# Part of a turned matrix's stores moved from the turning into the neighbour search, in a graph network of two layers

**Trace summary.** How to read it: one execution, slowest core, us unless ns; L and a number is a source line. 1 busy time by engine, 2 the same in 40 slices (tenths; PEclk the granted TensorE clock), 3 DMA queues, 4 the chain that set the end, 5 groups by cost and what they waited for, 6 DMA issues and landing times.

```text
span 1476.0 us, 16637 instructions
## 1 busy us (share of the span) xinstructions
PE 1216.4 (82%) x5630; PEld 943.6 (64%) x5630; DVE 1159.6 (79%) x1092; ACT 906.8 (61%) x1025; POOL 215.6 (15%) x270
## 2 busy tenths in 40 slices
PE   2666676777899798898887569788999999997977
PEld 2555565656688665555544457667778888886866
DVE  3446765677788679999999958678888888896967
ACT  1554565567777544434445558677787877775755
POOL 0000000000000001011111386577720000000000
PEclk9768888898999899999999789899999999999989
DMA  8999899988887200000000768787859999697973
GB/s 314 422 411 383 356 360 354 346 336 314 324 335 277 90 0 0 0 14 0 14 0 14 278 269 327 265 329 269 312 190 354 381 365 375 256 355 289 388 283 137
DMA packets 56384, 372.23 MB, mean 252 GB/s; under 512 B 5904, under 2 KB 14864, under 8 KB 34320
## 3 DMA queue, kind: packets, MB, share of 16 engines
q1 hardware_dynamic: 34640, 291.91, 51.9%
q10 hardware_dynamic: 17600, 71.31, 11.8%
q0 software_dynamic: 4096, 8.40, 1.7%
HBM read 300.29 MB, written 71.30 MB: 252 GB/s over the span
## 4 chain that ended last, share of the span: by engine, by line
PE 27%; DVE 13%; issue 10%; POOL 6%; DMA 4%; ACT 4%; DVEq 0%; ACTq 0%; POOLq 0%
PE ps L435 8%; PE ps L430 8%; PE ps L431 7%; DVE top_val L923 7%; POOL work L1120 6%; DVE top_idx L926 2%; DMA out_x<-tmp_c 2%; DMA work<-scaled_rows,near_idx 2%; DVE low L864 1%; ACT work L766 1%; ACT high L646 1%; ACT stream L700 1%; PE ps L518 1%; PE ps L519 1%; PE ps L520 1%
## 5 line engine op out<-in xcount | busy, mean ns | idle before, releaser
L864 DVE TENSOR_TENSOR low<-stream,high 128x1024 fp32r<-128x1024 f32 x384 | 456.0, 1220 | 66.2 <-ACT high L646 34.3
L646 ACT ACTIVATE high<-stream 128x1024 fp32r<-128x1024 f32 x384 | 400.4, 1057 | 120.1 <-PE ps L435 108.4
L430 PE MATMUL ps<-high,op_hi 128*128 128x512 f32 x768 | 309.1, 403 | 38.3 <-ACT high L646 38.0
L431 PE MATMUL ps<-high,op_lo 128*128 128x512 f32 x768 | 303.3, 395 | 0.0
L435 PE MATMUL ps<-low,op_hi 128*128 128x512 f32 x768 | 242.6, 398 | 33.5 <-DVE low L864 33.5
L405 PE MATMUL ps<-ident,stream 128*128 128x128 f32 x1024 | 157.6, 313 | 70.9 <-ACT work L621 49.0
L621 ACT ACTIVATE work<-ps 128x1024 f32<-128x1024 f32 x128 | 130.4, 1019 | 129.7 <-DMA adjT<-work 115.3
L700 ACT ACTIVATE stream<-ps 128x2048 f32<-128x2048 f32 x64 | 118.3, 1878 | 148.0 <-DVE top_idx L926 108.0
L405 PEld LDWEIGHTS ps<-ident,stream 128*128 128x128 f32 x1024 | 142.6, 164 | 88.4 <-ACT work L621 55.7
L430 PEld LDWEIGHTS ps<-high,op_hi 128*128 128x128 f32 x768 | 146.9, 191 | 71.2 <-ACT high L646 38.3
L435 PEld LDWEIGHTS ps<-low,op_hi 128*128 128x128 f32 x768 | 146.2, 192 | 68.4 <-DVE low L864 38.2
(11 more groups left out here) (109 smaller groups left out, 1217.2 us busy)
## 6 DMA issues: line engine op xcount, KB each, us to landing
stream<-adjT SPq DMA_DIRECT2D x104, 2048.0 KB, 7.9
stream<-in_adj SPq DMA_DIRECT2D x32, 2048.0 KB, 13.9
adjT<-work ACTq DMA_DIRECT2D x64, 1024.0 KB, 8.0
stream<-adjT SPq DMA_DIRECT2D x4, 1024.0 KB, 7.9
scaled_rows<-work ACTq DMA_DIRECT2D x4, 512.0 KB, 3.2
work<-scaled_rows,near_idx POOLq DMA_INDIRECT x128
out_x<-tmp_c ACTq DMA_DIRECT2D x8, 256.0 KB, 3.7
w_sb<-in_L_gnn_W SPq DMA_DIRECT2D x4, 64.0 KB, 3.9
```

The lines of the kernel that those rows point to most:

```text
L430: mm(bank(par), op_hi[op][:, cols], a_hi, start=s == 0 and m == 0, stop=False)
L431: mm(bank(par), op_lo[op][:, cols], a_hi, start=False, stop=False)
L646: act_fn(high[:, s % RING, :], stream[:, UNITS[k][s // SPU], (s % SPU) * SW:(s % SPU + 1) * SW], ACT.Copy).then_inc(high_made, 1)
L864: v.tensor_tensor(low[:, s % RING, :], stream[:, UNITS[k][s // SPU], (s % SPU) * SW:(s % SPU + 1) * SW], high_f[:, s % RING, :], ALU.subtr ...
```

**Timings so far.**

| what | busy us, share of the span |
|---|---|
| TensorE matmuls | 1216.4 (82%) |
| VectorE | 1159.6 (79%) |
| ScalarE | 906.8 (61%) |
| MAX8 of the search, 32 of 4414 ns | 141.2 |
| FIND_INDEX8 of the search, 32 of 4419 ns | 141.4 |
| ScalarE copies of the Gram rows, 64 of 1878 ns | 118.3 |
| ScalarE copies to `work`, 128 of 1019 ns | 130.4, idle before them 129.7, of which 115.3 behind the stores of `adjT` |
| DMA over the span | 372.23 MB, 252 GB/s |

**Reference program.**

```python
def lap_mul(A, x):
    d = 1.0 / jnp.sqrt(jnp.sum(A, axis=-1))
    return d[:, None] * (A @ (d[:, None] * x))

z = leaky_relu(lap_mul(A, x) @ W1 + b1, 0.1)
d2 = sq[:, None] + sq[None, :] - 2.0 * (z @ z.T)      # sq = sum(z * z) by row
S = exp(-sqrt(max(d2, 0) + 1e-10) / 2)
S = where(rank within the row < 4, S, 0)
x = layernorm(x + lap_mul(S + A, x) @ W2 + b2)
h = relu(A @ (x @ W3) + b3)
h = relu(A @ (h @ W4) + b4)
x = layernorm(x + h)
```

**Modification.** 24 of the 64 pieces of the turned matrix (those with `g <= c` except twelve) aren't stored while the matrix is turned: ScalarE makes the high part straight from PSUM, VectorE the low part, and nothing goes to `work` or `adjT`. They are loaded again during the search, three quarters of its row blocks taking one each: TensorE turns a piece in two halves of eight 128 x 128 blocks into banks 6 and 7, ScalarE copies them, and SyncE's queue stores them. The Gram row is computed in three parts of three, three and two banks in the other six banks. `x` is loaded in eight parts, each after its chunk of the matrix, and the weights after the seventh chunk. The wait of VectorE for the store of the output rows goes from step 16 of a chunk to the place in the next one where `tmp_c` is written again. The loads of the first units of the next pass come behind the last of the 24 stores.

```diff
+WITH_LATER = (0, 1, 2, 3, 4, 5)
+LPQ = len(WITH_LATER)
+NLATER = 4 * LPQ
+STORED_EARLY = {5: (1, 4), 6: (0, 2, 4, 6), 7: (0, 1, 3, 4, 6, 7)}
+LATER = [(c, g) for g in range(NGRP) for c in range(g, NC) if g not in STORED_EARLY.get(c, ())]
+STORES = [(c, t) for c in range(NC) for t in range(NGRP) if (c, TURN_GROUPS[c][t]) not in LATER]
+STORE_NO = {ct: w for w, ct in enumerate(STORES)}
+STORED_BY = [[sum(cc <= c and w % 2 == i for w, (cc, _) in enumerate(STORES)) for i in range(2)] for c in range(NC)]
...
+def is_later(n):
+
+    return (n // SUBS, TURN_GROUPS[n // SUBS][n % SUBS // SPG]) in LATER
+
+
+def copied_before(n):
+
+    return sum(not is_later(m) for m in range(n))
...
-            sp.dma_start(xs[:, :, :], x.rearrange("(b p) d -> p b d", p=P)).then_inc(inputs_in, 16)
-            for i, w in enumerate((w1, w2, w3, w4)):
-                sp.dma_start(w_sb[:, i, :], w).then_inc(inputs_in, 16)
-            for i, b in enumerate((b3, b4)):
-                sp.dma_start(b_col[:, i:i + 1], b.rearrange("(p a) -> p a", a=1)).then_inc(inputs_in, 16)
-            sp.dma_start(b1_all[:, :], b1.partition_broadcast(P)).then_inc(inputs_in, 16)
-            sp.dma_start(b2_all[:, :], b2.partition_broadcast(P)).then_inc(inputs_in, 16)
-
+            def load_x(c):
+                sp.dma_start(xs[:, c * RB:(c + 1) * RB, :], x[c * CW:(c + 1) * CW, :].rearrange("(b p) d -> p b d", p=P)
+                             ).then_inc(x_in[c], 16)
...
+                load_x(c)
+                if c == WEIGHTS_AT:
+                    load_weights()
...
+            def load_later(n):
+                c, grp = LATER[n]
+                src = adj[c * CW:(c + 1) * CW, grp * CW:(grp + 1) * CW].rearrange("(r p) j -> p r j", p=P)
+                sp.dma_start(later_in[:, n % 2, :].rearrange("p (r j) -> p r j", r=RB), src
+                             ).then_inc(later_loaded[n % 2], 16)
+
+            def store_later(n):
+                c, grp = LATER[n]
+                sp.wait_ge(later_copied, 2 * n + 2 + LATER_FREE)
+                sp.dma_start(adjT[c, :, grp * GW:(grp + 1) * GW], later_out[:, n % 2, :]
+                             ).then_inc(later_stored[n % 2], 16)
+
+            sp.wait_ge(high_made, REST_SPLIT[0 - NU])
+            sp.wait_ge(low_made, REST_SPLIT[0 - NU])
+            for n in range(2):
+                load_later(n)
+            for n in range(NLATER):
+                if n + 2 < NLATER:
+
+                    sp.wait_ge(later_turned, 2 * n + 2)
+                    load_later(n + 2)
+                store_later(n)
+
+            sp.wait_ge(later_turned, 2 * NLATER)
+            for i in range(2):
+                sp.wait_ge(later_stored[i], 16 * (NLATER // 2))
...
+            def turn_later(k, i, half):
+
+                if half == 0:
+                    pe.wait_ge(later_loaded[i % 2], 16 * (LPQ // 2) * k + 16 * (i // 2 + 1))
+
+                pe.wait_ge(later_copied, 2 * LPQ * k + (2 * i + half + LATER_FREE))
+                for m in range(2):
+                    for r in range(RB):
+                        at = r * CW + (2 * half + m) * P
+                        last = nc.tensor.transpose(ps[:, 6 + m, r * P:(r + 1) * P], later_in[:, i % 2, at:at + P],
+                                                   ident[:, :])
+                last.then_inc(later_turned, 1)
+
+            with pe.Fori(0, NB // QB) as k:
+                for ib in range(QB):
+                    par = ib % 2
+                    pe.wait_ge(gram_l_made, QB * k + (ib + 1))
                     g_hi, g_lo = high[:, par, 0:P], high[:, par, P:2 * P]
-                    for j in range(NC):
-                        if j % (NC // 2) == 0:
-
-                            pe.wait_ge(gram_out, 4 * k + (2 * par + j // (NC // 2) + 1))
-                        cols = slice(j * CW, (j + 1) * CW)
-                        mm(ps[:, j, :], g_hi, op_hi[1][:, cols], start=True, stop=False)
-                        mm(ps[:, j, :], g_lo, op_hi[1][:, cols], start=False, stop=False)
-                        mm(ps[:, j, :], g_hi, op_lo[1][:, cols], start=False, stop=False)
-                        last = mm(ps[:, j, :], pick[:, :], sq_row[:, cols], start=False, stop=True)
-                        if j % (NC // 2) == NC // 2 - 1:
-                            last.then_inc(gram_ready, 1)
-            pe.wait_ge(gram_out, 2 * NB + FREE)
+                    for t, (j0, j1) in enumerate(PIECES):
+                        slot = (3 * ib + t) % 2 * 3
+
+                        pe.wait_ge(gram_out, 3 * QB * k + (3 * ib + t + 1))
+                        for j in range(j0, j1):
+                            acc = ps[:, slot + j - j0, :]
+                            cols = slice(j * CW, (j + 1) * CW)
+                            mm(acc, g_hi, op_hi[1][:, cols], start=True, stop=False)
+                            mm(acc, g_lo, op_hi[1][:, cols], start=False, stop=False)
+                            mm(acc, g_hi, op_lo[1][:, cols], start=False, stop=False)
+                            last = mm(acc, pick[:, :], sq_row[:, cols], start=False, stop=True)
+                        last.then_inc(gram_ready, 1)
+                        if t < 2 and ib in WITH_LATER:
+                            turn_later(k, WITH_LATER.index(ib), t)
...
+                    if is_later(n):
                         m = EARLY_AT[c][s]
+                        act.wait_ge(turned, n + 1)
                         if m >= RING:
                             act.wait_ge(sub_used, m - RING + 1)
-                        act_fn(high[:, m % RING, :], buf, ACT.Copy).then_inc(high_made, 1)
+                        act_fn(high[:, m % RING, :].rearrange("p (m i) -> p m i", m=SB), turned_now, ACT.Copy
+                               ).then_inc(high_made, 1)
...
+                        w = STORE_NO[c, grp]
+                        if s % SPG == 0 and w >= 2:
+
+                            act.wait_ge(turned_stored[w % 2], 16 * (w // 2))
+                            cc, tt = STORES[w - 2]
+                            if SPG * tt in EARLY_AT[cc]:
+                                act.wait_ge(low_made, EARLY_AT[cc][SPG * tt + SPG - 1] + 1)
...
+            def copy_later(g, i, half):
+
+                if half == 0 and not (isinstance(g, int) and i < 2):
+                    act.wait_ge(later_stored[i % 2], 16 * (LPQ // 2) * g + 16 * (i // 2))
+                    fixed(act)
+                act.wait_ge(later_turned, 2 * LPQ * g + (2 * i + half + 1))
+                fixed(act)
+                act_fn(later_out[:, i % 2, half * SW:(half + 1) * SW].rearrange("p (m i) -> p m i", m=2), ps[:, 6:8, :],
+                       ACT.Copy).then_inc(later_copied, 1)
+
             def gram_row(g, i):
 
                 par = i % 2
 
                 act.wait_ge(idx_found, QB * g + (i + 1))
-                for h in range(2):
-                    act.wait_ge(gram_ready, 2 * QB * g + (2 * i + h + 1))
+                for t, (j0, j1) in enumerate(PIECES):
+                    slot = (3 * par + t) % 2 * 3
+                    act.wait_ge(gram_ready, 3 * QB * g + (3 * i + t + 1))
                     fixed(act)
-                    act_fn(rows[:, par, h * HW:(h + 1) * HW].rearrange("p (m i) -> p m i", m=HB),
-                           ps[:, h * HB:(h + 1) * HB, :], ACT.Copy).then_inc(gram_out, 1)
+                    act_fn(rows[:, par, j0 * CW:j1 * CW].rearrange("p (m i) -> p m i", m=j1 - j0),
+                           ps[:, slot:slot + j1 - j0, :], ACT.Copy).then_inc(gram_out, 1)
+                    if t < 2 and i in WITH_LATER:
+                        copy_later(g, WITH_LATER.index(i), t)
...
+                        if is_later(n):
+                            v.tensor_tensor(low[:, m % RING, :].rearrange("p (m i) -> p m i", m=SB),
+                                            ps[:, 2 + n % 3 * SB:2 + (n % 3 + 1) * SB, :],
+                                            high_f[:, m % RING, :].rearrange("p (m i) -> p m i", m=SB), ALU.subtract
+                                            ).then_inc(low_made, 1)
...
+                    if pass3:
+
+                        dve.wait_ge(y_stored, 16 * p + 16)
+                        fixed(dve)
...
-            stages3 = normalise(1, residual2, y_made) | {16: [lambda p, par, c: dve.wait_ge(y_stored, 16 * p + 16)]}
+            stages3 = normalise(1, residual2, y_made)
```

More of the change, by code:

```diff
@@ L124, in run_rest @@
             steps[t - REST_START[o]](o, c)
-def early_before(n):
-    return sum(SUBS * c + s < n for c in range(NC) for s in EARLY_AT[c])
 def units_landed(k, q):
@@ L135, in units_landed @@
     return before + 1 - sum(q in UNITS[m][:KEPT] for m in range(2, k + 1))
+EARLY_NO = {SUBS * c + s: m for c in range(NC) for s, m in EARLY_AT[c].items()}
 def run_stage(stages, s, prev, par):
@@ L197, in build @@
         rows = stream[:, 2:4, :]
+        later_in = stream[:, 0, :].rearrange("p (b n) -> p b n", b=2)
+        later_out = stream[:, 1, :].rearrange("p (b n) -> p b n", b=2)
```

(84 more changed lines are left out.)

10 lines of the change are left out of this document (2 added, 8 removed).

**Forecast.** DMA engines were taken to pace the turning, VectorE the search (TensorE in blocks with a piece), the output-row wait to delay the last pass: 1491 - 64 - 4 + 22 - 16 = 1429 us, 8 times in 10 between 1403 and 1460.

**After the run.** The edit saved 6.9% of the run time.

The changed kernel takes 1385.2 us (median of 4 runs, 1380.97 to 1386.91) against 1489.26 us (median of 4 runs too): a ratio of 0.9313, with a 95% interval from 0.9272 to 0.9355. That is 104 us less, where 62 were forecast, and outside the range (1403 to 1460 us).

A forecast was written before the change was run, and what follows sets the result against it.

The forecast's parts named there:

- the search was to cost 22 us: Search: TensorE, at 9.9 us in 24 row blocks with a piece, exceeds VectorE's 9.0 us; 22 us more.
- the moved wait was to save 16 us: Last pass: the wait for the output rows moves to where the store has long landed; 16 us gone.
- x in parts was to save 4 us: Start of the turning: the first matrix unit no longer queues behind 2 MB; about 4 us saved.
- 64 us for the postponed stores: Turning: 25.2 MB fewer stores at about 360 GB/s are 70 us, of which 64 us were taken as saved.
- off the path: Turning: the 24 pieces also lose a second ScalarE copy, for which no saving was counted.
- the 0.3 us for the joints: Search: joints between six- and two-bank work raise TensorE's block with a piece from 9.6 to 9.9 us.
- ScalarE's copies per block: Search: ScalarE's 3.6 us of copies per block, with about 2 us more, still fit.
- The rival, TensorE losing its full clock in the search: Search: 17.7 us per block in 24 blocks, +209 us, whole 1616 us; no own chance, slower overall had 0.04.

**Why the kernel became faster, and where the prediction failed.**

**The main cause** of the 104 us is the turning of the matrix, 76.9 us shorter. Two things make it up. Postponing 24 of the 64 pieces is worth 65.4 us: the old kernel with nothing changed but x loaded in parts turns its last block at 380.7 us, the new one at 315.3 us; about a third of that (22.9 us) is the bytes of the stores, most of the rest ScalarE's waits for the stores and its second copies. Loading x in parts is worth 11.1 us: with x and the weights put back at the head, the new kernel's turning ends at 326.4 us. Behind that comes the moved wait for the output rows, 30.7 us with that wait alone put back, and the search takes 1.4 us more.

**Where the forecast failed.** It was 43.8 us too long (1429 against 1385.2 us), nearly all of it from three terms: the search was to cost 22 us and cost 1.4, the moved wait was to save 16 us and saved 30.7, and x in parts was to save 4 us and saved 11.1. The largest term, 64 us for the postponed stores, came out right in size but not for its reason.

**That the postponed stores shorten the turning** held, and that its size was nearly right (64 us forecast, 65.4 measured) was luck, since the reason given for it did not hold. The prediction said that the DMA engines set the pace at about 360 GB/s, so that 25.2 MB less are 70 us less. With 24 spare stores of 1 MB put back, for which ScalarE copies nothing and does not wait piece by piece, the turning grew by only 22.9 us, and the DMA engines moved the old volume at 411 GB/s. In that run TensorE waited for loads of the matrix 19 times, 76.2 us; in the old kernel once, 21.8 us at the start, and 104.8 us for ScalarE's copies. Of the 65.4 us the bytes are 22.9; ScalarE's wait for the store two pieces back, added to them, makes 13.4 more (the turning then ends at 351.6 us); the second copies, added to both, make 26.2 more (377.8 us); 2.9 us stay open, perhaps in what VectorE reads and which buffer is used. The copies' share also holds something else: the old kernel made its second copy from `work`, the runs made it from PSUM, whose banks were then held longer; how much of the 26.2 us that is, no run shows. So the larger part is a loop through ScalarE: with two buffers it can't copy a piece until the store of the one before the last has landed, 8 us after its issue in the median, the copies that it makes between the landing and the next issue delay that issue, and the DMA engines run below what they can do. That these three make up nearly all of the loss is measured; how one delays the next is read from the order of the program and the timeline. The timeline of the kernel before shows one turn of this loop, with ScalarE idle for 3.40 us behind a store (ACTq is the issue of one):

```profile
262.90 1.03 ACT L621 ACTIVATE work<-ps 128x1024 f32<-128x1024 f32 x1
263.95 0.34 ACTq L626 DMA_DIRECT2D adjT<-work  x1
264.34 1.06 ACT L631 ACTIVATE high<-work 128x1024 fp32r<-128x1024 f32 x1 [0.41 <-PE ps L380]
265.30 0.58 ACT L635 ACTIVATE op_hi<-ps 128x512 fp32r<-128x512 f32 x1
269.28 1.03 ACT L621 ACTIVATE work<-ps 128x1024 f32<-128x1024 f32 x1 [3.40 <-DMA adjT<-work]
```

The prediction called the second copies "off the path"; alone they are worth 17.3 us, and 26.2 us within the loop. The parts depend on their order, as in any loop that passes through several engines; only their sum is fixed.

The rate of 357 GB/s looked like a limit. The Trainium skill, DMA: Bandwidth & Descriptors, section "Where 436 GB/s comes from", gives about 358 GB/s as one core's half of the HBM bandwidth, which it says binds for transfers between HBM and SBUF, and 435 GB/s as the ceiling of the ports into SBUF. The old turning lay on the first figure by chance: with one core at work the same volume passed at 411 GB/s over 338 us, above the first and under the second. Here the measurement decides.

**That x in parts is worth about 4 us** was too small by a factor of three: 11.1 us. The prediction counted 4 us for the 2 MB of x, but x and the weights together kept the first transpose back by 13.0 us (21.3 instead of 8.3 us), with the queue moving 149 to 302 GB/s in its first 16 us, and of this late start 11.1 us reached the end of the turning. In the old kernel, with all its stores, loading x in parts was worth 11.5 us.

**That the search gets 22 us longer** was the failed step on the cost side: it got 1.4 us longer. The prediction took TensorE's time for a block with a piece, 9.9 us, less VectorE's 9.0 us, times 24. The failure is in the times 24. Two of every eight blocks have no piece, and on them TensorE runs ahead into free banks, so eight blocks have to be added up on both sides. TensorE needed 6 x 9.25 + 15.2 = 70.7 us for them (distances of block starts where it did not wait). VectorE needed about 75 us, because it has other work between its searches; the prediction left that out, though 288.2 us for 31 blocks were 9.3 us each and not 9.0. Even 9.9 us a block would have made 6 x 9.9 + 15.2 = 74.6 us and cost next to nothing. From the tenth block to the eighteenth the maxima took 74.79 us in both kernels, with and without the pieces, and over the next eight 75.3 us in both; the 1.4 us are the first group, where five blocks in a row followed each other after 9.25 us instead of 8.97, before a light one had come. The sizes were off as well: a transpose costs 0.11 us in the search (16 of them lengthen a block from 7.5 to 9.25 us) and not the 0.13 us read from windows of the turning, and the 0.3 us for the joints were not needed. With every transpose of the search made twice, a block with a piece took TensorE 11.0 us and eight blocks 6 x 11.0 + 15.2 = 81.2 us; now TensorE set the pace, eight blocks took 81.9 us, and the search grew by 29.4 us (from 289.6 to 319.0). TensorE's margin in the new kernel was therefore about 4 us in eight blocks. (ScalarE's copies per block, 3.6 us in the prediction, were 118.3 / 32 = 3.7 us, which changes nothing.)

**The rival, TensorE losing its full clock in the search, did not come**; the granted clock of the search rose from 0.95 to 0.99 of 2.4 GHz, and to 1.00 with the transposes doubled. TensorE waited less for ScalarE, not more: 6.3 us in 4 waits ahead of the transposes and 0.7 us ahead of the Gram matmuls, against 34.1 us in 18 waits before. In the kernel before, TensorE stood idle for 3.14 us ahead of one row block, and the matmuls that followed ran at the lower level of 1.2 GHz, with 1.73 us per bank. That agrees with the Trainium skill, TensorE: Matmul & The Clock Gate, "What's actually happening": the throttled state is the default, and activity lifts it. The added work sits where TensorE was idle, and the fast clock was granted for more of the time.

**That the moved wait is worth 16 us** was right in kind and too small: 30.7 us with the wait alone put back into the new kernel. Two things were missing. The 16 us were read from one execution, in which two output stores held the pass up (20.7 us for VectorE). Three did in the profiled runs of two other kernels with the old wait (28.7 us in the new kernel with the wait back, 27.5 us in the old one with x in parts), while the median store landed after 3.4 and 3.5 us. And the prediction priced a wait by the time that TensorE stands still, while the clock is lost behind it too: with the wait back TensorE stood still for 23.5 us, and the same 638 matmuls of the last pass kept it busy for 148.4 instead of 141.7 us, at a granted clock of 0.92 instead of 0.99. Together that is the 30.3 us by which the last pass is longer in the profiled executions, about 10 us for each store that held it up and not 8.6. The profiled execution of the old kernel was 11 us faster than its median; a third held-up store in the other runs would explain that, but their waits were not recorded.

The terms can be added up from two profiled executions that both lie within about 1 us of the median of their kernel. From the old kernel with x in parts (span 1473.9 us, three stores held up) to the new one (1384.5 us) the turning is 65.4 us shorter, the stretch to the first maximum 0.9 longer, the search 1.4 longer, the stretch from there to the first store of output rows 3.0 longer, and the rest 29.3 shorter: -89.4 us. With the 11.5 us for x in parts that is 100.9 us, against 104.1 us by the medians, where the old kernel's own runs lie between 1481 and 1492 us. The 3.0 us (4.7 us against the old kernel itself) were in no forecast; the loads of the next pass, which now come behind the last postponed store, may be their cause, but no run shows it.

**What to carry to other kernels.**

A DMA share of 0.92 does not make a stage bound by bytes: look at who issues the transfers and what he waits for, since two buffers, the copies between them and the landing of the stores can make one loop; here each of the three that was put back, store, wait and copy, cost time. One quick sign is who ends the waits of the engine behind it: here that was ScalarE's copies, and a load only once. To price work that is moved into a stage with another limit, add it up over the whole pattern of iterations, not over the heaviest one, and compare with the pacing engine's total there. When a wait is hit by only some of the transfers, one profiled execution is one draw; look at a second one before its time goes into a sum, and add what the matmuls behind the wait lose by the lower clock.

**What the runs showed of the hardware.**

- One core moved reads and writes together at 411 GB/s over 338 us, with a DMA share of 1.01 (old volume, stores not waited for). A share of 0.92 stood beside 357 GB/s in the turning of the old kernel and beside 197 GB/s in 4 us of the loads at the head, so it told neither the rate nor how much more could pass.
- A store of 256 KB of output rows, issued beside loads of 2 MB, landed after 3.4 us in the median and 16.2 us at the longest (new kernel with the old wait); with the wait moved it was 7.9 and 18.3 us, and nothing waited for it.
- 16 transposes of 128 x 128 float32 in between matmuls cost TensorE 1.7 us at full clock, and a search with 768 of them kept a granted clock of 1.00.
- Three waits that stopped TensorE for 23.5 us in a last pass of 149 us cost 30.3 us: the granted clock fell from 0.99 to 0.92.
